# Last layer placed ahead of a branch, its norms applied by ScalarE; spare unit and square roots reordered

## The edit

- The last layer is done before the flag is read (and once more in the branch). Its chunks go by pairs: signs of a pair, then `@ Wo` of a later pair. Sums and residuals of chunks 0 to 3 are loaded during the last blocks of attention, into room that the last group leaves free; the store of the last block, the smallest denominator and the flag are worked in between.
- VectorE computes only scale and shift of the layer norm; ScalarE applies them (`ACT.Identity` with `scale` and `bias`).
- In attention the scores of VectorE's unit are issued in the group n % 5 == 2, which has no products, and no longer one unit ahead; the evacuation of the sums comes behind a whole unit and not in its middle.
- In stage C the first silu layer of the next turn's chunk 0 is moved ahead of this turn's last norms. The norms' square roots are left to one activation over 512 and one over 3584 columns behind the last turn, and tables are loaded by explicit preloads.

```diff
+                    if u == NG * NC - 3:
+                        early_tail_loads(0)
+                store_block(NG - 1, NG - 1, NC - 2)
...
+            def early_tail_loads(run):
+                sp.wait_ge(o_out, 32 * GH * ((NG * NC - 2 + 1, 2 * NG * NC + 1)[run]))
+                for c in range(GC):
+                    load_x2(c)
+                    load_sums(run, c)
+
+            def last_layer(run):
+                sp.wait_ge(pv_s, (run + 1) * NG * NC * KT + 3)
+                sp.wait_ge(gx_in, run * 128 + 64)
+                sp.wait_ge(o_out, 32 * GH * ((NG * NC, 2 * NG * NC + 1)[run]))
+                for c in range(GC, NC):
+                    sp.wait_ge(g_in[c % GC], run * 64 + 32)
+                    load_x2(c)
+                    if c < NC - 1:
+                        load_sums(run, c)
+                if run == 0:
+                    store_block(NG - 1, NG - 1, NC - 1)
+                    sp.wait_ge(o_out, 32 * GH * (NG * NC + 1))
+                sp.wait_ge(G["op"], run * NC + 1)
+                load_sums(run, NC - 1)
+                for c in range(NC):
+                    sp.wait_ge(G["out"], run * NC + (c + 1))
+                    sp.dma_start(x_rows(out[0], c), g_out[c % GC]).then_inc(g_stored[c % GC], 16)
                 for j in range(GC):
-                    load_sums(0, j, (g_in[j], g_again)[run])
-                    load_x2(0, j, (g_in[j], g_again)[run])
-                for j in range(2):
-                    store_block(gg, NG - 1, NC - 2 + j)
-                sp.wait_ge(o_out, 32 * GH * ((run + 1) * NG * NC + 1))
-
-            def load_sums(it, j, done):
-                for i in range(2):
-                    sp.dma_start(a_rn[j][:, i], o_d[i, :, bass.ds(it * (GC * CH) + j * CH, CH)].rearrange("(k p) t -> p k t", p=P)).then_inc(done, 16)
-
-            def load_x2(it, j, done):
-                sp.dma_start(g_x[j], x_rows(x2_d, it * GC + j)).then_inc(done, 16)
+                    sp.wait_ge(g_stored[j], (run + 1) * 32)
...
             straight_attention()
+            last_layer(0)
             sp.wait_ge(flag_s, 1)
             with sp.If(sp.value_load(flag[0:1, 0:1], min_val=0, max_val=1) > 0):
                 exact_shift()
                 attention(1)
...
-                        elif n % GP == 0:
-                            next_own(k + 1)
                         pe.wait_ge(exp_s, u * NGRP + (n - 1 + AHEAD))
                         scores(n, g % 2, j)
-                        if u == 0 and n == 0:
-                            next_own(1)
+                        if n % GP == 2:
+                            next_own(k + 1)
...
+            def last_layer(run):
+
+                def pair_of(c):
+                    return c % GC if c < NC - 1 else 0
+
+                def token_major(n, x, w):
+                    for s in range(ST):
+                        for k in range(KH):
+                            i = pe.matmul(pair_tm(n)[:, s, :], x[:, k, s * P:(s + 1) * P], w[:, k, :], start=(k == 0), stop=(k == KH - 1))
+                    return i
+
+                def done(name, c):
+                    pe.wait_ge(G[name], run * NC + (c + 1))
+
+                def attention_output(c):
+                    if c == GC - 1:
+                        pe.wait_ge(o_s, (run + 1) * NG * NC + 1)
+                    if c >= GC:
+                        done("out", c - GC)
+                    done("at", c)
+                    token_major(c % GC, a_rn[c][:, 1], wo).then_inc(G["op"], 1)
+
+                def signs(c0):
+                    for c in (c0, c0 + 1):
+                        done("xn", c)
+                        if c == NC - 1:
+                            done("out", GC)
+                        turn_tm_to_fm(pair_of(c), g_xn[c % GC]).then_inc(G["xT"], 1)
+                    for c in (c0, c0 + 1):
+                        done("xnT", c)
+                        token_major(pair_of(c), x3T[c % GC], wsgn).then_inc(G["y"], 1)
+
+                for c in range(GC):
+                    attention_output(c)
+                for c0 in range(0, NC - 2, 2):
+                    signs(c0)
+                    if c0 < GC:
+                        for c in (c0 + GC, c0 + GC + 1):
+                            attention_output(c)
+                if run == 0:
+                    pe.wait_ge(low_s, 2 * NG * NC + 1)
+                    done("x3", NC - 1)
+                    pe.matmul(ps[0:1, 7, 0:1], densel[:], lowest[:, 2:3], start=True, stop=True).then_inc(low_any, 1)
+                signs(NC - 2)
...
-                for layer, b in ((1, "01"), (2, "02")):
-                    for j in range(2):
-                        ready(f"z{layer}", j)
-                        if layer == 2:
-                            ready("zs1", j)
-                        for m in range(KH):
-                            i = act.activation(c_s[j][:, m, :], ps[:, 4 * (layer - 1) + 2 * j + m, :], ACT.Sigmoid, bias=col(b, m))
-                        i.then_inc(C[f"s{layer}"], 1)
+                def gates(n, layer, j):
+
+                    act.wait_ge(C[f"z{layer}"], n * 2 + (j + 1))
+                    for m in range(KH):
+                        i = act.activation(c_s[j][:, m, :], ps[:, 4 * (layer - 1) + 2 * j + m, :], ACT.Sigmoid, bias=col(f"0{layer}", m))
+                    i.then_inc(C[f"s{layer}"], 1)
+
+                if it == 0:
+                    gates(0, 1, 0)
+                gates(it, 1, 1)
+                for j in range(2):
+                    ready("zs1", j)
+                    gates(it, 2, j)
...
+                act.preload_act_table(ACT.Sigmoid if it < NC // 2 - 1 else ACT.Sqrt)
...
+                if it < NC // 2 - 1:
+                    gates(it + 1, 1, 0)
                 first_part(1, 1)
-                for j in range(2):
-                    ready("nq", j)
-                    act.activation(shq[:, bass.ds(it * (2 * CH) + j * CH, CH)], nq[j], ACT.Sqrt).then_inc(C["absq"], 1)
             act.wait_ge(km_n, 2 * NC)
+            act.wait_ge(C["nq"], NC)
             act.activation(kmax[:, 1:2], kmax[:, 0:1], ACT.Sqrt).then_inc(C["absq"], 1)
+            act.activation(shq[:, 0:CH], shq[:, 0:CH], ACT.Sqrt).then_inc(C["absq"], 1)
+            act.activation(shq[:, CH:T], shq[:, CH:T], ACT.Sqrt).then_inc(C["absq"], 1)
...
+            def last_layer(run):
+
+                for c0 in range(0, NC, 2):
+                    for c in (c0, c0 + 1):
+                        j = c % GC
+                        act.wait_ge(G["ln"], run * NC // 2 * LAST_LN + (c0 // 2 + 1) * LAST_LN)
+                        for s in range(ST):
+                            n = j * ST + s
+                            i = act.activation(g_xn[j][:, s, :], g_out[j][:, s, :], ACT.Identity, bias=rs_a[:, n, :], scale=rs_y[:, n, :])
+                        i.then_inc(G["xn"], 1)
+                    for c in (c0, c0 + 1):
+                        act.wait_ge(G["xT"], run * NC + (c + 1))
+                        copy(x3T[c % GC], pair(c % GC if c < NC - 1 else 0)).then_inc(G["xnT"], 1)
...
+                def silu(n, layer, j):
+
+                    dve.wait_ge(C[f"s{layer}"], n * 2 + (j + 1))
+                    for m in range(KH):
+                        i = dve.scalar_tensor_tensor(c_zs[j][:, m, :], ps[:, 4 * (layer - 1) + 2 * j + m, :], col(f"0{layer}", m), c_s[j][:, m, :], ALU.add, ALU.mult)
+                    i.then_inc(C[f"zs{layer}"], 1)
+                    dve.wait_ge(C[f"zs{layer}"], n * 2 + (j + 1))
+
+                def first_layer(n, j):
+
+                    dve.wait_ge(cq_in[j], n * 16 + 16)
+                    silu(n, 1, j)
+                    dve.tensor_tensor(c_h[j], c_q[j], c_zs[j], ALU.add).then_inc(C["h1"], 1)
+
+                if it == 0:
+                    first_layer(0, 0)
+                first_layer(it, 1)
+                for j in range(2):
+                    silu(it, 2, j)
+                    ready("h1", j)
+                    dve.tensor_tensor(c_h[j], c_h[j], c_zs[j], ALU.add).then_inc(C["r"], 1)
...
                 values(1)
+                if it < NC // 2 - 1:
+                    first_layer(it + 1, 0)
                 norms(1)
...
-            def own_power(step, i, free, between=None):
-
+            def own_power(step, i, free):
+
+                dve.wait_ge(own_step, step)
...
             def straight_attention():
 
-                own_exponent(0, 1)
-                last = NG * NC * NPER - 1
-                for k in range(last + 1):
+                for k in range(NG * NC * NPER):
                     u, p = divmod(k, NPER)
-                    if k < last:
-                        own_exponent((k + 1) % 2, k + 2)
-                    else:
-                        dve.wait_ge(own_step, own_done(k - 1))
-                        dve.sem_inc(own_step, 1)
-                    own_power(own_done(k) - 8, k % 2, k * GH - 1 if k >= 2 else None,
-                              (lambda: evacuate(u - 1)) if p == 0 and u else None)
```

(200 more changed lines are left out.)

3 lines of the change are left out of this document (removed).

## The program it belongs to

```python
x = x + L0_attn(layernorm(x))   # test-time-trained two-layer MLP: gradient step, then retrieval
x = x + L0_ffn(layernorm(x))    # 8 experts of 256x256, softmax gates with a threshold
x = x + L1_attn(layernorm(x))   # 16 heads of 16, rotary, softmax over all 4096 tokens, @ Wo + bo
x = x + layernorm(x) @ sign(weight).T
# x: (1, 4096, 256), float32
```

## The kernel as it stood

| what | before |
|---|---|
| median of 3 runs | 2850.93 us |
| the profiled execution, its own time | 2854.07 us |
| its span | 2852.3 us |
| granted TensorE clock, mean | 0.967 |
| busy: PE, DVE, ACT, POOL | 93%, 78%, 70%, 6% |
| chain that ended last: PE, ACT, DVE, issue | 71%, 15%, 10%, 3% |
| ScalarE's exponentials, 1280 of them | first starts at 919.2, last at 2744.5 us |
| the flag's product starts | 2753.56 us |
| first sums x reciprocals of the last layer | 2758.38 us |
| end of span | 2852.3 us |

### Its profile

How to read it: one execution, slowest core, us unless ns; L and a number is a source line. 1 busy time by engine, 2 the same in 40 slices (tenths; PEclk the granted TensorE clock), 3 DMA queues, 4 the chain that set the end, 5 groups by cost and what they waited for, 6 DMA issues and landing times.

```text
span 2852.3 us, 62924 instructions
## 1 busy us (share of the span) xinstructions
PE 2652.2 (93%) x27180; PEld 1087.3 (38%) x27180; DVE 2211.2 (78%) x4067; ACT 2000.1 (70%) x1545; POOL 179.2 (6%) x90
## 2 busy tenths in 40 slices
PE   6999888888887999999999999999999999999977
PEld 3555434343433333333333333333333333333336
DVE  4555667676767888888888888888888888888877
ACT  2222102020203999999999999999999999999951
POOL 2011103030303000000000000000000000000011
PEclk9999989898988999999999999999999999999999
DMA  3000103030305310211011112001111100000222
GB/s 121 30 30 30 44 8 103 31 105 28 100 19 105 76 20 19 47 37 19 11 25 23 33 19 46 15 11 20 32 37 34 18 17 15 11 11 17 97 80 74
DMA packets 101241, 115.37 MB, mean 40 GB/s; under 512 B 12553, under 2 KB 79379, under 8 KB 100883
## 3 DMA queue, kind: packets, MB, share of 16 engines
q1 hardware_dynamic: 99653, 110.21, 15.3%
q10 hardware_dynamic: 1302, 1.05, 0.1%
HBM read 68.78 MB, written 42.43 MB: 39 GB/s over the span
## 4 chain that ended last, share of the span: by engine, by line
PE 71%; ACT 15%; DVE 10%; issue 3%; DMA 0%; SPq 0%; DVEq 0%; ACTq 0%
PE ps L838 27%; PE ps L855 23%; ACT room L1115 13%; PE ps L627 7%; PE ps L771 6%; PE ps L700 2%; PE ps L608 2%; DVE room L1430 1%; ACT room L993 1%; PE ps L972 1%; PE ps L740 1%; DVE room L1226 1%; DVE ln_stats L1205 1%; DVE room L1270 1%; PE ps L782 1%
## 5 line engine op out<-in xcount | busy, mean ns | idle before, releaser
L1115 ACT ACTIVATE room<-ps 128x1536 f32<-128x1536 f32 x1280 | 1798.5, 1453 | 34.8 <-PE ps L838 6.8
L838 PE MATMUL ps<-room 99*32 99x512 bf16 x16384 | 1110.7, 380 | 27.2 <-DMA room<-shq 14.0
L855 PE MATMUL ps<-room 128*32 128x512 f32 x8192 | 1057.9, 592 | 1.0 <-ACT room L1115 1.0
L838 PEld LDWEIGHTS ps<-room 99*32 99x32 bf16 x16384 | 386.0, 95 | 998.4 <-ACT room L1115 567.4
L1493 DVE SCALAR_TENSOR_TENSOR room<-room 128x512 f32<-128x512 f32 x1024 | 708.5, 692 | 34.0
L993 ACT ACTIVATE room<-ps 128x1024 f32<-128x1024 f32 (+2 forms) x81 | 74.3, 932 | 561.6 <-PE ps L608 533.7
L627 PE MATMUL ps<-room 128*128 128x512 f32 x640 | 308.5, 639 | 37.1 <-DVE room L1366 17.4
L855 PEld LDWEIGHTS ps<-room 128*32 128x32 f32 x8192 | 246.3, 110 | 213.6 <-DVE room L1506 5.4
L1482 DVE TENSOR_SCALAR room<-ps 128x512 f32<-128x512 f32 x256 | 174.8, 683 | 195.3 <-PE ps L838 194.2
L771 PE MATMUL ps<-room 128*128 128x512 f32 x512 | 228.1, 603 | 6.6 <-DVE room L1415 6.6
L627 PEld LDWEIGHTS ps<-room 128*128 128x128 f32 x640 | 129.1, 206 | 200.6 <-issue 161.7
(11 more groups left out here) (138 smaller groups left out, 1317.8 us busy)
## 6 DMA issues: line engine op xcount, KB each, us to landing
room<-q_parts SPq DMA_DIRECT2D x192, 64.0 KB
room<-k_parts SPq DMA_DIRECT2D x24, 384.0 KB
room<-in_L_attn_x SPq DMA_DIRECT2D x16, 512.0 KB, 4.0
v_scratch<-room SPq DMA_DIRECT2D x8, 1024.0 KB, 5.1
room<-v_scratch SPq DMA_DIRECT2D x8, 1024.0 KB, 9.5
attn_scratch<-room SPq DMA_DIRECT2D x256, 32.0 KB, 1.7
room<-attn_scratch SPq DMA_DIRECT2D x16, 512.0 KB, 6.8
k_parts<-room SPq DMA_DIRECT2D x48, 128.0 KB, 3.8
```

The lines of the kernel that those rows point to most:

```text
L838: mm = pe.matmul(ps[VW * c:VW * (c + 1), bank, :], k_sb[par][0:QKROWS, h, keys], q_sb[j][0:QKROWS, h, :], start=True, stop=True)
L855: mm = pe.matmul(ps[VW * h:VW * (h + 1), ACC, :], v_sb[par][:, t, h * VW:(h + 1) * VW], prob[:, place(t * GH + h), :], start=(t == 0), sto ...
L1115: act.activation(prob[:, ring:ring + SIZE, :], ps[:, bank:bank + SIZE, :], ACT.Exp, scale=DK ** -0.5).then_inc(exp_s, 1)
```

## Measured

The edit saved 2.7% of the run time.

The kernel went from 2851.19 us to 2769.97 us (medians of 4 runs each): ratio 0.9725, 95% interval 0.9696 to 0.9755. The profiled execution of the changed kernel took 2769.02 us with a span of 2767.2 us, 85.1 us less than the 2852.3 us of before.

The account below looks back on a forecast made before the run. Attention was taken as held by ScalarE's exponentials, stage C by its chain between turns, the last layer by TensorE's products. 2850.9 - 12 + 0.5 - 27 gave about 2812 us, 8 times in 10 between 2797 and 2829.

Parts of the forecast that it names:

- Attention, forecast 0: Attention: ScalarE's exponentials stand back to back, so moving VectorE's unit into the group without products wins 0 us.
- The rival: Attention: VectorE evacuates late at 31 block boundaries, ScalarE starves 1.5 us each; with last-layer stalls about 2858 us; slower: 0.03.
- Stage C, forecast -11.5: Stage C: three turns without square roots and table loads between them save 12 us; late square roots return perhaps 0.5.
- the 4 us of the forecast: Stage C, between two turns: the second silu product can follow the first ones about 4 us earlier.
- where 0.5 had been added: Ahead of attention: late square roots over the first 512 columns put perhaps 0.5 us back.
- Last layer, forecast -27: Last layer: TensorE goes straight on after attention, the branch no longer between; end at 2825 against 2852.3, 27 us saved.
- about 3 us of waits beside 65 us of products: Last layer, TensorE: eight chunks of Wo, transposes and signs take 65 us, plus some 3 us waits, ending near 2815.5.
- where 8 had been allowed: End of last layer, after the last sum: the store about 3.5 us and the branch behind it about 4.5.

## Afterwards

### Why the prediction was wrong

The direction was right, and the size was off by half of the gain: 39 us were forecast, 81 came, to 2769.97 us against a range of 2797 to 2829. The main cause of the measured outcome is the move of VectorE's unit in attention, which the prediction priced at zero. Stage C gave 8.2 us more than forecast and the last layer 9.8 us less; that these two misses nearly cancel is luck.

**Attention, forecast 0, measured -48.2 us: the step that failed.** The prediction read the exponentials as standing back to back, since one lasts 1.453 us and they followed each other every 1.427 us, and concluded that ScalarE set the pace. A duration longer than the spacing shows only that neighbours overlap, not that the spacing is the smallest possible. The timeline of ScalarE in the kernel before says so itself:

```profile
1607.48 4.14 ACT L1115 ACTIVATE room<-ps 128x1536 f32<-128x1536 f32 x3
```

These three start at 1607.48, 1608.83 and 1610.16 us, 1.35 and 1.33 us apart, while their neighbours on both sides are up to 1.51 apart: ScalarE could go faster than its average of 1.427. In the changed kernel the duration is the same (1.455) and the average spacing 1.389 us. "ScalarE: Activation LUTs" of the Trainium skill, section "What ACT_TABLE_LOAD costs", has figures that cast the same doubt: an ACTIVATE with immediate scale and bias takes 186 ns + 0.833 ns per column, and neighbours overlap by about 93 ns. An estimate from that page is 186 + 1280 = 1466 ns for 1536 columns, and 1373 ns between starts; the trace agrees with the duration (1453) and goes below that spacing, down to 1.33 us.

What set the pace before was the round trip through a bank of PSUM. In each period of 16 units, five groups of scores (0 to 4) alternate between two sets of banks, so those of group 3 wait for the exponential of group 1. TensorE went on to the products behind group 1 at 1605.74 us; the exponential of group 1 started at 1605.97, since a score product lasts 0.38 us, longer than TensorE needs before it starts the next; it took 1.47 us, and 0.04 later, at 1607.48, the scores of group 3 started. In these 1.74 us TensorE had only the products behind group 1 (0.86) and the scores of group 2 (0.65), 1.51, because group 2 has no products. The difference, 0.23 us, is lost in each of 256 periods. "TensorE: Matmul & The Clock Gate" of the Trainium skill, section "Step-by-step: what each phase is for", says that the engine pulls weight loads ahead of products in flight. The trace agrees where nothing has to be waited for: the first loads of group 1's scores start at 1604.67 us, 0.42 ahead of their products (1605.09). Behind the wait loads and products of group 3 both start at 1607.48, and this is a small part of the loss, as the first of these products last 0.39 and not 0.38 us.

The four products of the unit, behind group 2's scores, add about 0.22 us of work to both round trips. The period falls from 7.14 to 6.92 us, 56 us for 256 of them; 48 of these show in the spread.

The runs bear it out. With this part of the change alone the kernel took 2799.61 us beside 2855.12, and the exponentials 1771.9 us beside 1825.3. In the changed kernel with the same four products in the same group but ahead of its scores they took 1825.9 us, nothing won. In the changed kernel with the four products back in their old place, so that only VectorE's order was new in attention, they took 1865.0 us. TensorE is the limit after the change: the chain stays on it, and it is busy for 57.00 us of 57.00.

Some 5 us of it were lost again near the end of attention (1777.1 us beside the 1771.9 of attention's part alone). GpSimd adds the bias to the residuals of chunks 0 to 3 there, and VectorE's steps stretch meanwhile. From the timelines of the changed kernel:

```profile
2597.91 10.65 POOL L1224 TENSOR_TENSOR room<-room,bo 128x1024 f32<-128x1024 f32 x4 [1695.12 <-DMA room<-x_scratch]
```

```profile
2601.02 2.50 DVE L1549 TENSOR_SCALAR room<-room 128x512 int32<-128x512 f32 x1
2603.44 2.88 DVE L1550 SCALAR_TENSOR_TENSOR room<-room 128x512 f32<-128x512 f32 x1
```

Those take 0.43 and 0.69 us elsewhere. VectorE then comes late to the evacuation, and ScalarE stands idle for 0.96, 3.32 and 0.95 us between 2613 and 2630 us. TensorE waits too, and from 2623 to 2630 us its granted clock is 0.76. With attention's part alone, where no such additions run, ScalarE is never idle there. No run took out the additions alone, so their share is argued from this overlap in time.

**The rival did not come.** It was that VectorE, with no unit in hand, reaches the evacuation late at every block and ScalarE starves by 1.5 us each time. Between 1100 and 2600 us of the changed kernel TensorE never waits for VectorE, and VectorE waits for its evacuation by at most 0.2 us. A stall of that size came only with the unit in its old place, 1.3 us for each of 31 boundaries, and by another way: VectorE was early at the evacuation, waited 4.3 us, and then read its next unit late. In the new place TensorE needs the unit's bank two groups later, which leaves VectorE that time to read it; this reason is read from the program and the waits, not tested apart.

**Stage C, forecast -11.5, measured -19.7 us: right mechanism, size short.** Both table loads and the square roots left the chain between two turns, and the first silu of the next turn stands ahead of the norms:

```profile
478.62 0.69 ACT room L1081
...
479.40 1.42 DVE room L1408 x2
480.85 1.91 DVE room L1416
482.76 0.59 DVE kmax L1509
```

Of the four first residual sums of the turns, the second stands 4.55 us earlier (495.83 beside 500.38); that is the 4 us of the forecast. But a turn gives 19.7 / 3 = 6.6 us. Some 1.7 us more come inside it: the last gate sum of the same turn stands 6.23 us earlier (518.22 beside 524.45). Most of it is TensorE itself, whose products there are granted a clock of 0.71 and not 0.65; those that shrank most, before and after:

```profile
514.99 2.46 PE L608 MATMUL ps<-ident,room 128*128 128x128 f32 x12 [0.77 <-ACT room L993]
...
521.55 2.44 PE L771 MATMUL ps<-room 128*128 128x512 f32 x4
```

```profile
510.11 1.41 PE L610 MATMUL ps<-ident,room 128*128 128x128 f32 x12 [0.77 <-DVE room L1271]
...
515.79 1.98 PE L773 MATMUL ps<-room 128*128 128x512 f32 x4
```

Why the clock was higher there no run tried. The late square roots cost nothing: from the last rope's tail to the first exponential it is 12.2 us before (907.08 to 919.24) and 12.1 after (887.39 to 899.51), where 0.5 had been added.

**Last layer, forecast -27, measured -17.2 us: the term that was too large.** The forecast put about 3 us of waits beside 65 us of products. Overlooked was the order of the SP queue, which issues the transfers one after the other: the store of output chunk 0, ready at 2703.15, stands behind the store of the last block's sums and the load of the last sums, which wait for VectorE's second reciprocal. The residual of chunk 4 reuses that buffer, and TensorE stood idle for 7.51 us at that place alone. The chain of the changed kernel:

```profile
2710.29 1.68 DVE room L1576
2711.98 0.34 SPq L488
...
2715.15 1.67 DMA attn_scratch<-room
2716.84 0.40 SPq L554
...
2717.80 6.43 DMA out<-room
...
2724.35 1.23 DVE room L1654
```

With stores 0 and 1 issued first, the kernel took 2760.55 us, and the last exponential to the end 81.4 us and not 90.6, so 26.4 us less than before: the forecast's 27. The costs of the products (14.08 us for four chunks of Wo), of the last sum and of the branch behind the last store held: 7.4 us from the last sum's end to the end of the span, where 8 had been allowed.

### What to carry to other kernels

An engine whose activations overlap in the trace is not thereby the limit: compare their average spacing with the tightest one in the same trace (1.427 and 1.33 us here), and count the round trip, from the end of the scores through the exponential back to the next use of the bank, against what the other engine has to do meanwhile. Spare work belongs into the stretch that both short round trips share; ahead of the scores of the same group it won nothing. When buffers are reused, read the queue that stores them in order, since a store stuck behind an unrelated wait moves the whole pipeline.

### What was not expected of the hardware

A wait of TensorE can hardly be seen in its busy time. In each period of 7.14 us of the kernel before it lost 0.23 us, 3%, and yet it showed as busy for 56.59 of 57.00 us, since a score product lasts 0.38 us from start to end while TensorE goes on to the next long before. The loss shows in starts: 24 scores held TensorE for 1.54 us where two groups take 1.30. While four additions ran on GpSimd, VectorE's steps of 0.43 and 0.69 us took 2.50 and 2.88 us, and some 5 us of a full pipeline were lost near there, though both engines had idle time on average. And a table load took 1.28 us with the next activation starting 0.01 us behind it.
